# The start of the second attention: order of the loads, place of the first scores, and queue of the second row

### What is the reference?

```
xqkv = x @ Wqkv                       # q: 16 heads, k and v: 4 heads, 128 wide
xq, xk = rotary(xq), rotary(xk)
scores = einsum('bqhd,bkhd->bhqk', xq, repeat(xk, 4)) * 128 ** -0.5
probs  = softmax(scores + causal)
attn   = einsum('bhqk,bkhd->bqhd', probs, repeat(xv, 4))
out    = attn @ Wo
```

### What was edited?

The loads of the first query head and the first keys are put in another order. First the high pieces of columns 0 to 511, then the low pieces of the same columns (a semaphore of their own, `low_first`), then the high pieces of columns 512 to 1023. The sync engine then waits until the first row of maxima is written, and only then issues the high pieces of columns 1024 to 2047 and the low pieces of columns 512 to 2047. Behind these it writes and reads the second row, which the scalar engine's queue did before, and only then loads the values and the next head's queries; before, it loaded the values once the first row had come in and the next queries once the second had. The scalar engine keeps the first row alone and then raises `exped`. On the tensor engine both scores of the first unit run right behind the first 12 maxima, ahead of the wait for the last high pieces and of all later maxima; the waits for the rest of the low pieces move to unit 2.

```diff
--- before.py
+++ after.py
@@ -1533,7 +1533,6 @@
     RING = 5
     QUERIES = 3
     GROUP = H1 // G1
-    STEPPED = 2
     PARTS = ((0, CHUNK, 4), (CHUNK, 2 * CHUNK, 12), (2 * CHUNK, T, None))
 
     @classmethod
@@ -1638,6 +1637,7 @@
         kk_in = [m.sem("kk_in0"), m.sem("kk_in1")]
         v_in = [m.sem("v_in0"), m.sem("v_in1")]
         high_in = [m.sem(f"high_in{n}") for n in range(len(plan.PARTS))]
+        low_first = m.sem("low_first")
         blank = m.sem("blank")
         max_done = m.sem("max_done")
         max_used = m.sem("max_used")
@@ -1698,13 +1698,19 @@
             for n, (first, last, tiles) in enumerate(plan.PARTS):
                 for to, head in ((q, 0), (kk, H1)):
                     sp.dma_start(to[:, 0, 0, first:last], a["qk1_scr"][head, :, 0, first:last]).then_inc(high_in[n], 16)
-            sp.dma_start(q[:, 0, 1, :], a["qk1_scr"][0, :, 1, :]).then_inc(q_in[0], 16)
-            sp.dma_start(kk[:, 0, 1, :], a["qk1_scr"][H1, :, 1, :]).then_inc(kk_in[0], 16)
-            sp.wait_ge(row_in[0], 16)
+                if n == 0:
+                    for to, head in ((q, 0), (kk, H1)):
+                        sp.dma_start(to[:, 0, 1, first:last], a["qk1_scr"][head, :, 1, first:last]) \
+                          .then_inc(low_first, 16)
+                if n == 1:
+                    sp.wait_ge(row_out[0], 16 * CT)
+            sp.dma_start(q[:, 0, 1, CHUNK:T], a["qk1_scr"][0, :, 1, CHUNK:T]).then_inc(q_in[0], 16)
+            sp.dma_start(kk[:, 0, 1, CHUNK:T], a["qk1_scr"][H1, :, 1, CHUNK:T]).then_inc(kk_in[0], 16)
+            send_row(0, 1)
+            read_row(0, 1)
             load_v(0)
-            sp.wait_ge(row_in[1], 16)
             sp.dma_start(q[:, 1, :, :], a["qk1_scr"][1, :, :, :]).then_inc(q_in[1], 16)
-            for c in range(plan.STEPPED, CHUNKS):
+            for c in range(2, CHUNKS):
                 send_row(0, c)
                 read_row(0, c)
             load_q(2)
@@ -1883,13 +1889,11 @@
 
         @block.scalar
         def _(act):
-            for c in range(plan.STEPPED):
-                act.wait_ge(mx_ready, c + 1)
-                for t in range(CT):
-                    act.dma_start(row_runs(0, c, t), turned_rows(c, t)).then_inc(row_out[c % 2], 16)
-                act.wait_ge(row_out[c % 2], 16 * CT)
-                at = slice(c * CHUNK, (c + 1) * CHUNK)
-                act.dma_start(row[:, at], bcast(a["row_scr"][0:1, at], [P, CHUNK])).then_inc(row_in[c], 16)
+            act.wait_ge(mx_ready, 1)
+            for t in range(CT):
+                act.dma_start(row_runs(0, 0, t), turned_rows(0, t)).then_inc(row_out[0], 16)
+            act.wait_ge(row_out[0], 16 * CT)
+            act.dma_start(row[:, 0:CHUNK], bcast(a["row_scr"][0:1, 0:CHUNK], [P, CHUNK])).then_inc(row_in[0], 16)
             act.sem_inc(exped, 2)
 
             def round_out(h, c):
@@ -1970,9 +1974,7 @@
             pe.wait_ge(high_in[1], 32)
             for n in range(plan.PARTS[0][2], plan.FIRST):
                 max_tile(0, n)
-            pe.wait_ge(high_in[2], 32)
-            pe.wait_ge(q_in[0], 16)
-            pe.wait_ge(kk_in[0], 16)
+            pe.wait_ge(low_first, 32)
             for h in range(H1):
                 if 0 < h < H1 - 1:
                     pe.wait_ge(q_in[(h + 1) % plan.QUERIES], 16 * ((h + 1) // plan.QUERIES + 1))
@@ -1981,10 +1983,18 @@
                         pe.wait_ge(kk_in[g % 2], 16 * (g // 2 + 1))
                 for u in range(PU):
                     tiles = plan.maxima_at(h, u)
+                    if h == 0 and u == 0:
+                        score(h, u, 0)
+                        score(h, u, 1)
+                        pe.wait_ge(high_in[2], 32)
+                    if h == 0 and u == 2:
+                        pe.wait_ge(q_in[0], 16)
+                        pe.wait_ge(kk_in[0], 16)
                     if h == 0 and u == plan.CATCH_UP:
                         pe.wait_ge(q_in[1], 16)
                     for s in range(2):
-                        score(h, u, s)
+                        if h > 0 or u > 0:
+                            score(h, u, s)
                         for tile in tiles[s:s + 1]:
                             max_tile(*tile)
                     for bank in range(2):
```

### What did one profiled run look like?

One profiled execution on the slowest core, in us unless ns is written; L12 is line 12 of the kernel. 1 busy time (PEld: TensorE's weight loads), 2 busy tenths in 40 slices (PEclk: granted clock), 3 DMA queues, 4 the chain that ended last, 5 costly groups with the idle time before them and its releaser, 6 DMA issues. The chain is left out here.

```text
span 2151.9 us, 44111 instructions
## 1 busy us (share of the span) xinstructions
PE 1946.0 (90%) x16576; PEld 1194.8 (56%) x16576; DVE 1656.8 (77%) x3616; ACT 1150.5 (53%) x1706; POOL 1022.6 (48%) x919
## 2 busy tenths in 40 slices
PE   4699989998779969995999999999999999988998
PEld 3432223333645544442577777777777777777565
DVE  6589889984665668886999999999999999613565
ACT  3425777786234422332567777777777777700332
POOL 0000120002005416663588888888888888900232
PEclk8669999999869989997999999999999999999899
DMA  1260000000020014455343243234222232261000
GB/s 52 62 127 1 1 1 1 2 2 9 7 98 1 1 20 118 122 151 166 60 124 80 80 119 80 80 80 119 80 80 80 80 80 60 51 251 77 2 20 20
DMA packets 166274, 142.36 MB, mean 66 GB/s; under 512 B 81132, under 2 KB 142460, under 8 KB 160704
## 3 DMA queue, kind: packets, MB, share of 16 engines
q1 hardware_dynamic: 165728, 139.21, 23.3%
q10 hardware_dynamic: 352, 0.53, 0.1%
HBM read 76.09 MB, written 46.56 MB: 57 GB/s over the span
## 5 line engine op out<-in xcount | busy, mean ns | idle before, releaser
L1795 POOL TENSOR_TENSOR attn_low<-attn_prob,attn_high 128x1024 f16<-128x1024 f32 (+2 forms) x448 | 604.1, 1370 | 127.9 <-ACT attn_prob L1909 127.4
L1909 ACT ACTIVATE attn_high<-attn_shift 128x1024 f16<-128x1024 f32 (+2 forms) x448 | 320.3, 715 | 259.1 <-DVE attn_shift L1863 205.9
L1960 PE MATMUL attn_o_ps<-attn_v,attn_high 128*128 128x129 f16 x2176 | 388.0, 219 | 2.1 <-POOL attn_low L1795 2.1
L1961 PE MATMUL attn_o_ps<-attn_v,attn_high 128*128 128x128 f16 x2176 | 388.0, 220 | 0.0
L1962 PE MATMUL attn_o_ps<-attn_v,attn_low 128*128 128x129 f16 x2176 | 386.9, 218 | 0.0
L876 DVE TENSOR_REDUCE attn_part<-attn_ring_ps 128x1 f32<-128x512 f32 (+3 forms) x576 | 341.4, 654 | 46.6 <-PE attn_ring_ps L955 23.6
L942 ACT ACTIVATE attn_prob<-attn_score_ps 128x1024 f32<-128x1024 f32 (+3 forms) x320 | 268.8, 901 | 107.9 <-PE attn_score_ps L1003 106.9
L1863 DVE TENSOR_TENSOR attn_shift<-attn_score_ps,attn_row 128x1024 f32<-128x1024 f32 (+3 forms) x384 | 308.8, 818 | 18.0 <-PE attn_score_ps L1940 17.3
L1909 ACT ACTIVATE attn_prob<-attn_shift 128x1024 f32<-128x1024 f32 (+2 forms) x448 | 315.8, 705 | 0.0
L1823 DVE TENSOR_REDUCE attn_part<-attn_max_ps 128x1 f32<-128x512 f32 x384 | 262.1, 685 | 44.1 <-PE attn_max_ps L1924 40.6
L1197 POOL TENSOR_TENSOR f_hid_pieces<-f_hid,f_hid_pieces 128x512 f16<-128x512 f32 x72 | 83.0, 1155 | 383.1 <-ACT f_hid_pieces L1278 382.6
(11 more groups left out here) (215 smaller groups left out, 3122.2 us busy)
## 6 DMA issues: line engine op xcount, KB each, us to landing
qk_scr<-qkv_qk SPq DMA_DIRECT2D x80, 256.0 KB
attT_scr<-attT SPq DMA_DIRECT2D x64, 256.0 KB, 2.4
attn_row<-row_scr SPq DMA_DIRECT2D x62, 256.0 KB, 3.4
attn_q<-qk_scr SPq DMA_DIRECT2D x15, 1024.0 KB, 5.1
wo_attT<-attT_scr SPq DMA_DIRECT2D x15, 1024.0 KB, 9.8
v_scr<-qkv_v SPq DMA_DIRECT2D x16, 258.0 KB, 3.4
attn_v<-v_scr SPq DMA_DIRECT2D x4, 1032.0 KB, 7.5
row_scr<-attn_mxT SPq DMA_DIRECT2D x248, 0.5 KB
```

The lines of the kernel that those rows point to most:

```text
L1795: ins = pool.tensor_tensor(low[:, u % plan.RING, s, off:CHUNK], prob[:, u % 2, s, off:CHUNK], high[:, u % plan.RING, s, off:CHUNK], ALU.su ...
L1909: ins = act.activation(out, shift[:, u % 2, s, off:CHUNK], ACT.Exp, scale=SCALE)
L1960: pe.matmul(o_ps[:, t, 0:VO], ph, vh, start=start, stop=False, skip_group_check=True)
L1961: pe.matmul(o_ps[:, t, 0:D1], ph, vl, start=False, stop=False, skip_group_check=True)
```

### How fast was the old version?

| | |
|---|---|
| time, median of 3 (lowest to highest) | 2153.83 us (2153.35 to 2155.46) |
| profiled execution | 2153.59 us, span 2151.9 us |
| PE busy | 1946.0 us (90%) |
| DVE busy | 1656.8 us (77%) |
| ACT busy | 1150.5 us (53%) |
| POOL busy | 1022.6 us (48%) |
| mean granted TensorE clock | 0.94 |

### Did it help?

About level: a run takes 0.18% less time than it did.

The change takes the median from 2154.95 to 2151.79 us (20 runs each): ratio 0.9982, with a 95% interval of 0.9974 to 0.9990. By the ratio that is 0.18% of 2153.83 us, or 3.9 us, with 2.2 to 5.6 us inside the interval; the two medians themselves lie 3.2 us apart. The profiled execution took 2150.91 us.

What follows compares the result with a forecast made beforehand. The vector engine was taken to set the second attention's pace. A stall 4.1 us shorter, less 0.5 for contention, plus 0.3 for the first row, left 3.9 us gained: 2149.9 us, range 2147.2 to 2153.0.

Steps and rivals of the forecast that it cites:

- this wait and its end at the masked row: At the second attention's start, the vector engine's stall behind the scalar queue's second row ends with the masked row, 4.1 us earlier.
- contention and the late thirteenth maximum: At the first row's read, loads issued about 1006 us compete; 512 KB for the first maximum behind the scores takes 1.8; 0.5 us off.
- The term that was nothing: At the first row's write in the second attention's head, going out among fewer loads adds 0.3 us to the gain.
- that the lead is kept as it is: Behind the second attention's head the vector engine has hardly any idle time, so the 3.9 us are kept to the end.
- its way to a slower kernel: Tensor clock, 1.00 at 1035 to 1040 us, rises ten microseconds later, costing 9 us, for about 2159 us; slower had 0.08.
- The second row: On the sync queue in the second attention's head, it should land near 1017 us, ahead of the third unit.

### Why was the prediction right, and where its terms were off?

Times here count from the issue of the first load of the second attention, unless they are over 990 (then from the span's start); "the stage" ends with the last matmul by the values, and the "hold" is the sync engine's wait, new in the change, that issues the last loads only once the first row is written. Units of scores count from 0. The first twelve tiles of maxima run ahead of the first scores; the thirteenth runs behind them, needs the last loads, and is reduced by the vector engine ahead of its first subtraction.

**The cause.** The kernel became 0.18% faster, mainly because the vector engine's first subtraction no longer waits behind the second row on the scalar engine's queue. Before, it stood idle for 5.38 us and began its subtractions at 18.66 us, 4 us after its masked row was there. With only the second row moved to the sync queue it began at 14.54 us, and the stage was 3.7 us shorter; with only the loads and the first scores put in the new order it still waited on the scalar queue, began at 18.15, and the stage was 0.4 us shorter. The prediction named this wait and its end at the masked row, and the traces show both for the row moved alone; with the whole change the wait ended at the thirteenth maximum, 0.45 us later. That this part carries the gain rests on the traces: the timed ratio of the kernel with only the second row moved, 0.9994 (0.9982 to 1.0007), does not tell it from no gain.

**The total.** 3.9 us were forecast; the timed ratio gives 3.9 (2.2 to 5.6), and the stage's marks give 2.8 to 3.5 (891.6 and 891.8 us before, 888.3 and 888.8 after). The total was right, but in part by luck: two errors of opposite sign nearly cancelled.

**The term that was mis-sized: contention and the late thirteenth maximum.** The prediction took 0.5 us off the 4.1 us of the stall, for the loads that are held until the first row is written and then go out beside that row's read; it gave the 512 KB of them that the thirteenth maximum needs 1.8 us. They cost 1.5 us. From the read's issue to the mask's start it was 1009.41 - 1006.01 = 3.40 us before, 4.51 after, and 3.20 with the change less that hold: the masked row was 1.04 us later, counted from the first load. Over all eight traces this distance is 4.23 to 4.51 us in the three with the hold and 3.19 to 3.50 in the five without. The thirteenth maximum's matmul began at 1011.94, 5.07 us after the first of the held loads was issued and not 1.8, and its reduction ended the wait 0.45 us behind the masked row. So the stall shrank by 4.06 - 1.04 - 0.45 = 2.57 us, and without the hold the first subtraction stood at 14.64 us instead of 16.09. In this trace the late maximum alone sets that time: the subtraction starts right behind it, and a row masked sooner would not have brought it forward. The held loads, 1.28 MB (512 KB of high pieces and 768 KB of low ones), are issued on the sync queue from 1006.87, the very moment of the read on the scalar queue. The Trainium skill, "DMA: Bandwidth & Descriptors", in the section on queues, rings and completion order, says that each DMA engine takes turns between the queues that have work for it; the trace agrees with that (4.51 us beside the loads, 3.20 without).

**The term that was nothing.** 0.3 us were put on for a first row that is written among fewer loads. From the write's issue to the read's it took 3.73 us before and 3.69 after; with the change less its hold 3.92.

**The step that did not hold: that the lead is kept as it is.** The prediction said that the vector engine has hardly any idle time behind the start of the stage, from a window at 1035 us. Up to unit 3 that is not so: there it waits for tiles of the tensor engine, whose granted clock is at 0.50 (1.2 GHz) for much of the time. The lead of 2.57 us was 2.14 at unit 2 and 3.53 at unit 3. From unit 2 to unit 3 it took 6.02 and 6.12 us in two traces before, with a clock that fell to 0.50 in between, and 4.63 and 4.65 in two traces of the change, with a clock that rose to 1.00 in between and stayed there; with the second row moved alone, with the orders alone, and with the change less its hold it took 5.64, 5.81 and 5.71. The score matmuls of unit 3, for which its subtraction waits, start 0.43 us apart before and 0.22 with the change. This gave back about 1.4 us, less some 0.45 us lost ahead of unit 2. The prediction had the clock as its way to a slower kernel; it went the other way.

When the clock rose differs: in the six traces of the other kernels it rose while the tensor engine was still busy with unit 2, ahead of the idle stretch that follows (1.53 to 1.54 us), and was back at 0.50 before unit 3's scores were done; in both traces of the change it rose only inside that stretch (1.12 us), and unit 3's scores ran at 1.00. Why the whole change puts it there is not settled: filling the tensor engine during the stall held the clock up through it (1.00 from 1007 to 1015), and it still fell before unit 3.

**The second row.** It was forecast to land at about 1017, ahead of the third unit. GpSimd waited for it until 1019.49. That is 1.4 us later, counted from the first load, than before, when the load issued behind its arrival went out at 1017.17. It was still ahead of that unit's subtraction at 1022.36, which the tensor engine's scores released, so the miss cost nothing that the trace shows.

**What the other parts are worth.** The stage took 887.9 us with the second row moved alone and 887.9 with the change less its hold, against 888.3 and 888.8 with the whole change. In these single traces the new order of loads and first scores adds nothing, and the hold costs 1.45 us at the first subtraction, most of which is gone by unit 3. The timed runs don't tell these kernels apart.

### What carries over to other kernels?

When an engine's program waits for a transfer, everything behind that wait in its program waits too, signals to other engines included (here the vector engine stood idle for 5.38 us): look at what stands behind a queue's wait, not only at the data, and move transfers that are needed later to a queue with nothing urgent behind it. A load held back "out of the way" of a small transfer can land in the way of the next one, and be late itself: the hold spared the row's write 0.2 us at most, cost its read 1.3, and made a tile of maxima late that was needed first. And a lead in a stage where the tensor engine's clock is still going up and down isn't carried along unchanged; read the granted clock there before counting on it.

### What did the hardware show unexpectedly?

Four stretches of the kernel before (length, busy time by engine, PE clock, DMA share, GB/s):

```profile
1010.00:1012.00 2.00, 0.00 (x0) 0.00 (x0) 0.00 (x0) 0.00 (x0) 0.56 (x1) 1.00 0.84 252
1013.00:1015.00 2.00, 0.00 (x0) 0.00 (x0) 0.38 (x2) 0.43 (x1) 0.00 (x0) 0.50 0.18 72
1023.00:1026.00 3.00, 1.29 (x6) 0.29 (x3) 2.79 (x5) 1.17 (x2) 0.00 (x0) 1.00 0.00 0
1027.00:1029.00 2.00, 2.00 (x6) 0.69 (x5) 1.36 (x3) 0.00 (x0) 2.00 (x1) 0.50 0.01 1
```

The granted clock goes up and down several times in the first 35 us of the stage, and not with the idle time at the same moment. In the kernel before it was 1.00 at 1010 to 1012 us, within the tensor engine's 6.8 us of idling, and 0.50 again from 1013; it was up at 1023 to 1026, with the engine busy 1.3 us of the 3, and down at 1027 to 1029, with the engine busy all the time. In the kernel after, it even rose inside an idle stretch: 0.50 up to 1023.75 and 1.00 from 1024, with the engine idle from 1023.11 to 1024.23. The Trainium skill, "TensorE: Matmul & The Clock Gate", in the part on the clock gate, says that the throttled state is the default and that activity releases it, with two levels, 1.2 and 2.4 GHz; the trace agrees with the levels (score matmuls of 512 columns start 0.43 us apart at 0.50, and 0.22 at 1.00) and with the stretch in which the idling engine was filled with 26 matmuls, where the clock stood at 1.00 from 1007 to 1015.
